# Storing half a block of output as 120 partitions and 8

**Trace summary.** The page is one execution under the profiler, slowest core; times in us unless marked ns, Lnnn a source line. Parts: engine busy times, 40 slices in busy tenths (PEclk is TensorE's granted clock), DMA queues, the critical chain, the costliest instruction groups (busy, mean ns, idle before and its releaser), DMA issues.

```text
span 3803.3 us, 51022 instructions
## 1 busy us (share of the span) xinstructions
PE 3474.4 (91%) x14838; PEld 2202.7 (58%) x14838; DVE 3191.0 (84%) x8226; ACT 2268.9 (60%) x4237; POOL 2802.7 (74%) x2600
## 2 busy tenths in 40 slices
PE   8899998999999998999989998999999999888888
PEld 6555555555556555556555565565556566555555
DVE  4688888888888888888888888888888988888887
ACT  4456665666556665566556665566566666555555
POOL 0677777777777777777777777777777777777775
PEclk9999999999999999999999999999999999999999
DMA  8999999999999999999999999999999999999997
GB/s 294 334 411 410 410 410 408 403 403 409 405 397 410 410 409 404 409 410 399 404 406 402 410 407 409 398 405 410 407 402 407 409 409 409 405 410 408 396 405 307
DMA packets 455883, 1518.59 MB, mean 399 GB/s; under 512 B 48025, under 2 KB 73625, under 8 KB 455321
## 3 DMA queue, kind: packets, MB, share of 16 engines
q0 software_dynamic: 373248, 1359.12, 89.6%
q1 hardware_dynamic: 82356, 156.20, 11.4%
HBM read 1399.51 MB, written 115.62 MB: 398 GB/s over the span
## 4 chain that ended last, share of the span: by engine, by line
DMA 46%; issue 23%; POOL 14%; DVE 13%; PE 4%; SPq 1%; ACT 0%; POOLq 0%; ACTq 0%; DVEq 0%
DMA corners<-corner_table,idx_cur 45%; POOL corners L392 14%; DVE corners L581 7%; DVE val L590 5%; PE acc L737 2%; DVE trow L529 1%; PE zo L690 0%; PE acc L690 0%; DMA corner_table<-trow 0%; PE vt L724 0%; SPq L255 0%; PE xt L690 0%; DMA corners<-in_x 0%; PE vt L698 0%; PE vt L821 0%
## 5 line engine op out<-in xcount | busy, mean ns | idle before, releaser
L392 POOL DMA_INDIRECT corners<-corner_table,idx_cur x2592 | 2800.7, 1081 | 968.9 <-issue 827.8
L737 PE MATMUL acc<-val_c,w_cko 128*128 128x384 f32 x6912 | 2377.5, 489 | 0.0
L581 DVE SCALAR_TENSOR_TENSOR corners<-corners,wts_cur 128x512 f32<-128x512 f32 x2592 | 1940.1, 749 | 516.8 <-DMA corners<-corner_table,idx_cur 415.6
L431 ACT ACTIVATE val<-corners,wts_cur 128x256 f32<-128x256 f32 x2592 | 1275.4, 507 | 1006.5 <-DVE corners L581 1001.9
L737 PEld LDWEIGHTS acc<-val_c,w_cko 128*128 128x128 f32 x6912 | 1260.9, 191 | 719.4 <-issue 18.7
L590 DVE SCALAR_TENSOR_TENSOR val<-corners,wts_cur,val 128x256 f32<-128x256 f32 x2592 | 1239.2, 478 | 5.3 <-ACT val L431 5.1
L724 PE MATMUL vt<-ident,val 128*128 128x128 f32 x5184 | 832.8, 280 | 302.1 <-DVE val L590 300.6
L724 PEld LDWEIGHTS vt<-ident,val 128*128 128x128 f32 x5184 | 603.4, 142 | 624.7 <-DVE val L590 430.2
L438 ACT COPY val_c<-vt 128x768 f32<-128x768 f32 x864 | 690.3, 799 | 324.7 <-PE vt L724 323.2
L690 PE MATMUL xt<-xs,woff_c 128*96 128x384 f32 x492 | 190.5, 484 | 0.0
L690 PE MATMUL zo<-xs,woff_c 128*96 128x384 f32 (+3 forms) x532 | 190.5, 459 | 0.0
(11 more groups left out here) (80 smaller groups left out, 658.6 us busy)
## 6 DMA issues: line engine op xcount, KB each, us to landing
corner_table<-trow SPq DMA_DIRECT2D x48, 1536.0 KB, 14.7
corners<-corner_table,idx_cur POOLq DMA_INDIRECT x2592, 16.5
out<-out_sb SPq DMA_DIRECT2D x96, 384.0 KB, 8.8
xs<-in_x SPq DMA_DIRECT2D x74, 384.0 KB, 8.4
corners<-in_x SPq DMA_DIRECT2D x6, 768.0 KB, 7.9
xs<-in_x SPq DMA_DIRECT2D x4, 672.0 KB, 8.7
trow<-in_L_conv_w SPq DMA_DIRECT2D x2, 1152.0 KB, 12.7
corner_table<-zeros SPq DMA_DIRECT2D x8, 192.0 KB, 14.6
```

What stands on the lines that cost most here:

```text
L392: nc.gpsimd.indirect_dma_start(out=corners[:, slot, j, :], out_offset=None, in_=tables[m], in_offset=bass.IndirectOffsetOnAxis(ap=idx_cur[ ...
L431: nc.scalar.activation(val[s % 2][:, j, :], corners[:, slot, j, 0:C], ACT.Copy, scale=wts_cur[par][:, col:col + 1]).then_inc(product, 1)
L581: nc.vector.scalar_tensor_tensor(rows[:, :, 0, :], rows[:, :, 1, :], wts_cur[par][:, col:col + 1], rows[:, :, 0, :], ALU.mult, ALU.add).th ...
L737: mm = nc.tensor.matmul(acc[oh][:, 0:GPIX], w_cko[:, half * TAPS + tap, oh * P:(oh + 1) * P], val_c[s % 2][:, half, :], start=(tap == 0 an ...
```

**Old kernel.**

- median of 3 runs: 3807.73 us
- the profiled execution, its span: 3805.07 us, 3803.3 us
- TensorE matmul busy: 3474.4 us (91%)
- VectorE busy: 3191.0 us (84%)
- GpSimd busy: 2802.7 us (74%)
- ScalarE busy: 2268.9 us (60%)
- gathers' queue (q0): 1359.12 MB: 89.6% of 16 engines' span
- sync queue's transfers (q1): 156.20 MB: 11.4%
- chain that ended last: DMA 46%, issue 23%, GpSimd 14%, VectorE 13%
- VectorE waiting for a gather (L581): 415.6 us

**Computes.**

```python
om = _conv3x3(x, w_off) + b_off[None, :, None, None]
off_x, off_y = om[:, 0:K], om[:, K:2 * K]
mask = jax.nn.sigmoid(om[:, 2 * K:3 * K])
...
sy = off_y + ky[None, :, None, None] + gy[None]
sx = off_x + kx[None, :, None, None] + gx[None]
val = jax.vmap(_bilinear_sample)(x, sy, sx)      # four corners of each point
val = val * mask[:, None]
out = jnp.einsum('nckhw,ock->nohw', val, w.reshape(COUT, CIN, K))
inv = gamma * jax.lax.rsqrt(var + EPS)
out = out * inv[None, :, None, None] + (beta - mean * inv)[None, :, None, None]
return jax.nn.relu(out)
```

**Patch.** Each store of half a block, until now one transfer of 128 partitions, is issued as two on the same queue: partitions 0 to 119 and partitions 120 to 127. Both count up the same semaphore, so its awaited values double. The bytes stored are the same.

```diff
+MOST = 120
...
                 if h == 1:
-                    sp.wait_ge(stored[0], b * 16 + 16)
+                    sp.wait_ge(stored[0], b * 32 + 32)
                 elif b > 0:
-                    sp.wait_ge(stored[1], b * 16)
+                    sp.wait_ge(stored[1], b * 32)
                 sp.sem_inc(out_free, 1)
-                sp.dma_start(out_v[m][:, :, i * PIX + h * GPIX:i * PIX + (h + 1) * GPIX],
-                             out_sb[h][:, :, :]).then_inc(stored[h], 16)
+                for o, end in ((0, MOST), (MOST, P)):
+                    sp.dma_start(out_v[m][o:end, :, i * PIX + h * GPIX:i * PIX + (h + 1) * GPIX],
+                                 out_sb[h][o:end, :, :]).then_inc(stored[h], 16)
...
             for h in range(GROUPS):
-                sp.wait_ge(stored[h], 16 * BLOCKS)
+                sp.wait_ge(stored[h], 32 * BLOCKS)
```

**Outcome.** Change in run time: +0.27%.

With the store in two pieces the kernel took 3815.55 us (median of 11 runs, 3814.07 to 3820.4), against 3805.3 us for the kernel before, run beside it (11 runs, 3803.16 to 3809.09). The ratio is 1.0027, 95% interval 1.0019 to 1.0035: 10 us slower, where 52 us faster was forecast. The profiled execution took 3817.03 us, its span is 3815.2 us.

What follows compares the result with a forecast made beforehand. The prediction took one straggling DMA engine as the bound. Relieving it of 94 us of stores would gain only the others' slack, 64 us, less 12 us for eight engines' extra stores: net some 52 us, 3755 us, range 3715 to 3812.

Steps and rivals of the forecast that it cites:

- the prediction's price: Stores on one DMA engine: a sixteenth of 37.7 MB, 2.36 MB, takes 94 us at 25.3 GB/s.
- the assumption that the straggler is the engine relieved: Split stores: one engine, presumably the last, gets no stores; the sum takes 94 us off the straggler.
- the 0.78 for faster: Whole kernel: chance 0.78 that the change makes it faster, with 3755 us predicted.
- The DMA engines bind, and one of them binds the rest: Gathers: every gather needs all sixteen DMA engines, so one straggler sets the pace at 25.3 GB/s; the others have slack.
- The strongest way to the other side: Split stores: the straggler is among the eight engines getting single partitions; the end moves by 12 us to 3820.
- the chance for slower, 0.12: Whole kernel: chance 0.12 that the change makes it slower.
- That 120 partitions spread over fifteen engines and 8 over eight: Split stores: 120 partitions go as fifteen shares of 8, the other 8 as single partitions to eight engines.
- The slack of the others: Other fifteen engines: they bind next at 413 GB/s, 1.8% over the middle's 405.5, which is 64 us of some 3570.

**Why the prediction was wrong.**

**The main cause.** In this kernel one of the sixteen DMA engines is behind the others, and it sets the pace of every gather; it is called the straggler below. The change gives one partition more of each store to eight engines, and the straggler is one of those eight. Its share of the stores, 94 us by the prediction's price, grew by an eighth, 12 us by this estimate; the kernel became 10 us slower. The engine that the change freed of stores was one that had time to spare. With two equal pieces of 64 partitions, as many issues as in the change and every engine at its old share, the kernel took 3805.57 us against 3805.34 us before. With three partitions more instead of one on the first seven engines it took 3837.41 us, 32 us more.

**The step that failed** is the assumption that the straggler is the engine relieved. The prediction reasoned that one engine gets no stores, "presumably the last", and took 94 us off the straggler. The windows of the end show that one engine is behind, by their 25 GB/s at a share of 0.06, but not which one. Nothing in the rows of before tied it to the last, and most of the 0.78 for faster stood on that. The runs put it elsewhere (engines counted in the order in which a transfer on few of them is taken to use them). With 9 partitions of each store instead of 8 on the first seven engines alone the kernel took 3817.37 us, 12 us more, so the straggler is among these seven. On another chip 10 on the first two alone cost nothing (3806.38 us against 3807.09 us), so there it is neither of these; if both chips have the same straggler, it is among the third to the seventh. The Trainium skill, "DMA: Bandwidth & Descriptors", section "Latency and other measured facts", calls engines 7 and 15 usually slower. If its numbers follow that order, counted from 0, the run with 3817.37 us puts the straggler among 0 to 6, and there the measurement decides.

**What was right.** The DMA engines bind, and one of them binds the rest: every run's time followed the stores on one engine, and further issues and packets by themselves cost nothing that could be seen. The strongest way to the other side, that the straggler gets a single partition more and the end moves by 12 us, is what happened; the chance for slower, 0.12, was too low, and the range left out the 3815.55 us. That 120 partitions spread over fifteen engines and 8 over eight fits 672 more small packets, 7 per store. The price of 94 us for a sixteenth of the stores holds (2.36 MB at 25.3 GB/s is 93 us, a slip without weight): one eighth of it is 12 us, and the three kernels that put one partition more on the straggler, cut as 120 and 8, as 112, 8 and 8, and as 112, 7 and 9, cost 10 to 12 us.

**The slack of the others** was taken as 64 us from the GB/s of the end against the middle. With 16 partitions more of each store on the first engine the kernel took 3917.05 us, 110 us over before instead of the 188 that they are worth, so that engine had some 78 us to spare. The size was near, for this one engine; it had no bearing, because the straggler was not relieved.

**What stays open.** Which engine it is exactly, whether it is the same on every chip, and why it is behind, no run settles. Alone it moves 25 GB/s, a sixteenth of the middle's 405, so the rows show it behind and do not show it slow; it may as well have more to carry. One candidate is a line of the profile's page of the kernel before; under it stands one microsecond of the end:

```profile
q8 instruction: 120, 1.97, 0.2%
...
3782.00:3783.00 1.00, 0.67 (x5) 0.47 (x4) 0.87 (x3) 0.56 (x2) 0.00 (x0) 1.00 0.12 41
```

These 1.97 MB of instructions, were they all on one engine, would be 78 us of its time at 25.3 GB/s, enough to put it behind. Against it stands the second line: 16 GB/s more than the straggler's 25 for one microsecond are 16 KB, the size of one such packet, and the share of 0.12 is two engines, so this one, if it was one, ran beside the straggler. The end of every other kernel here has such a microsecond too, at 41 to 45 GB/s. No view names the engines of the rest. That relieving the straggler would make the kernel faster is not shown: of the cuts tried, only that into 96, 15 and 17 gave it less, 7 partitions of each store, and there the first engine was behind.

**What to carry to other kernels.**

In this kernel the end of the profile, with one DMA engine working on alone (25 GB/s at a share of 0.06), showed that the engines were unevenly full, and the cut of a transfer decided which engine got more. Before taking load off an engine, find out which one is behind: cuts of one small transfer that load different engines tell it, here at 12 us for an eighth of an engine's share of the stores. By the packet counts, a piece whose partition count 16 does not divide moved load between engines in every run here that had one, and in the change it landed on the wrong one.

**What the runs showed of the hardware that was not expected.**

- One of sixteen engines is behind in the kernel before, in the kernel with the change and with three partitions more on seven engines: each time it works on alone at 25 GB/s for some 9 us at the end. It is not the one that the piece of 120 leaves out, and by the run with pieces of 112, 7 and 9 (+12 us with the eighth at its old share) not the eighth.
- Two engines took a quarter more of the stores, with 18 more packets per store and four issues in place of one, at no cost (ratio 0.9998, 0.9989 to 1.0007).
- A piece of 17 partitions went to one engine: with pieces of 96, 15 and 17 each store had 16 more packets, 32 = 16 + 15 + 1, and the kernel took 110 us more.
